# Denominators of a head in 8 rows of one tensor, one reciprocal per chunk, spread by shuffles

## The diff under test

The mask for the denominators gets a third axis: with the mask of half k, the sum of head r lands in 8 of the 16 columns of its head, the first 8 for half 0 and the last 8 for half 1. The maxima of half 0 are written to one tensor `den`, and those of half 1 are merged into it by a second maximum (the rows of the other half hold zero there). One reciprocal of 128x512 inverts both halves. A shuffle within groups of 32 partitions then spreads the 8 rows of a head to 16 rows of `rec`, once for each half, and the quotient reads `rec`. In the main loops shuffle 0 stands behind the low half of block 10, which waits for the reciprocal; shuffle 1 stands where the second reciprocal stood.

```diff
-    mask = (r // HD == c // HD).astype(np.float32)
+    mask = np.zeros((P, 1 + KE, PW), np.float32)
+    mask[:, 0] = r // HD == c // HD
+    for k in range(KE):
+        mask[:, 1 + k] = (c // HD == k) & (r // HD == c % HD // (HD // KE))
...
-                nc.vector.tensor_tensor(kvd[:].rearrange("p h s c -> p (h s) c"),
-                                        mask[:].rearrange("p (o c) -> p o c", o=1).to_broadcast([P, 2 * KE, PW]),
-                                        k_sum[:].rearrange("p h s o -> p (h s) o").to_broadcast([P, 2 * KE, PW]),
-                                        ALU.mult).then_inc(s_kvt, 1)
+                for h in range(KE):
+                    nc.vector.tensor_tensor(kvd[:, h, :, :], mask[:, 1 + h:2 + h, :].to_broadcast([P, 2, PW]),
+                                            k_sum[:, h, :, :].to_broadcast([P, 2, PW]), ALU.mult).then_inc(s_kvt, 1)
...
             def denominators(c, dens=wp):
 
                 dve.wait_ge(s_atp, c + 1)
-                for k in range(KE):
-                    for r0 in (0, P // 2):
-                        r1 = P // 2 - r0
-                        nc.vector.tensor_scalar(att[r0:r0 + P // 2, k, :], dens[k][r1:r1 + P // 2, :], EPS_DEN, None,
-                                                ALU.max).then_inc(s_den, 1)
-
-            def invert(c, k):
-                dve.wait_ge(s_den, c * G + 2 * k + 2)
-                nc.vector.reciprocal(att[:, k, :], att[:, k, :]).then_inc(s_rden, 1)
+                after(dve, s_rec, c * KE)
+                after(dve, s_att, c * KE)
+                for r0 in (0, P // 2):
+                    r1 = P // 2 - r0
+                    nc.vector.tensor_scalar(den[r0:r0 + P // 2, :], dens[0][r1:r1 + P // 2, :], EPS_DEN, None,
+                                            ALU.max).then_inc(s_den, 1)
+                for j, r0 in enumerate((0, P // 2)):
+                    r1 = P // 2 - r0
+                    dve.wait_ge(s_den, c * G + j + 1)
+                    nc.vector.scalar_tensor_tensor(out=den[r0:r0 + P // 2, :], in0=dens[1][r1:r1 + P // 2, :],
+                                                   scalar=EPS_DEN, in1=den[r0:r0 + P // 2, :],
+                                                   op0=ALU.max, op1=ALU.max).then_inc(s_den, 1)
+
+            def invert(c):
+                dve.wait_ge(s_den, c * G + G)
+                nc.vector.reciprocal(den[:], den[:]).then_inc(s_rden, 1)
+
+            def spread(k):
+
+                nc.vector.stream_shuffle(rec[:, k, :], den[:], [k * HD + r // HD * (HD // KE) for r in range(PW)]
+                                         ).then_inc(s_rec, 1)
 
             def quotients(c, k):
 
-                dve.wait_ge(s_rden, c * KE + k + 1)
-                nc.vector.tensor_tensor(att[:, k, :], yp[k][:], att[:, k, :], ALU.mult).then_inc(s_att, 1)
+                dve.wait_ge(s_rec, c * KE + k + 1)
+                nc.vector.tensor_tensor(att[:, k, :], yp[k][:], rec[:, k, :], ALU.mult).then_inc(s_att, 1)
...
-            def hidden(f, n):
+            def hidden(f, n, inverted=None):
+                if inverted is not None:
+                    dve.wait_ge(s_rden, inverted + 1)
                 dve.wait_ge(s_hh, f * 2 * KF + n + 1)
...
@@ -1349,9 +1374,10 @@
                 hidden(f, 9)
                 if attention:
                     denominators(c + 1)
-                    invert(c + 1, 0)
-                hidden(f, 10)
+                    invert(c + 1)
+                hidden(f, 10, inverted=c + 1 if attention else None)
                 if attention:
+                    spread(0)
                     quotients(c + 1, 0)
                 stats_x1(c)
                 if attention:
@@ -1359,7 +1385,7 @@
                 hidden(f, 11)
                 scale_shift(ln_2, c)
                 if attention:
-                    invert(c + 1, 1)
+                    spread(1)
                 hidden(f, 12)
                 if attention:
                     quotients(c + 1, 1)
```

More of the change, by code:

```diff
@@ L90, in build @@
         ident = sb("ident", [P, P])
-        mask = sb("mask", [P, PW])
+        mask = sb("mask", [P, 1 + KE, PW])
         pos_cols = sb("pos_cols", [P, NB, T, 2])
@@ L130, in build @@
         att = sb("att", [P, KE, CH])
+        den = sb("den", [P, CH])
+        rec = sb("rec", [P, KE, CH])
         att_hi = sb("att_hi", [P, KE, CH], F32R)
@@ L237, in build @@
         s_rden = sem("rden_ready")
+        s_rec = sem("rden_spread")
         s_att = sem("att_ready")
@@ L561, in _ @@
             late = [wp[0], wp[1], ffp[0], ffp[1]]
-            pe.wait_ge(s_kvt, 1 * 3)
+            pe.wait_ge(s_kvt, 1 * 4)
             scaled(0)
@@ L709, in _ @@
             both(NB - 3, True)
-            pe.wait_ge(s_kvt, 2 * 3)
+            pe.wait_ge(s_kvt, 2 * 4)
             with pe.Fori(NB - 2, NCH - 2) as f:
@@ L1067, in head_matrices @@
                     nc.vector.tensor_tensor(kvn[:, h, :, :], sums[:, :, 0:PW],
-                                            mask[:].rearrange("p (o c) -> p o c", o=1).to_broadcast([P, 2, PW]),
-                                            ALU.mult).then_inc(s_kvt, 1)
+                                            mask[:, 0:1, :].to_broadcast([P, 2, PW]), ALU.mult).then_inc(s_kvt, 1)
                 dve.wait_ge(s_sum, (b + 1) * KE)
-                nc.vector.tensor_tensor(kvd[:].rearrange("p h s c -> p (h s) c"),
-                                        mask[:].rearrange("p (o c) -> p o c", o=1).to_broadcast([P, 2 * KE, PW]),
-                                        k_sum[:].rearrange("p h s o -> p (h s) o").to_broadcast([P, 2 * KE, PW]),
-                                        ALU.mult).then_inc(s_kvt, 1)
+                for h in range(KE):
+                    nc.vector.tensor_tensor(kvd[:, h, :, :], mask[:, 1 + h:2 + h, :].to_broadcast([P, 2, PW]),
+                                            k_sum[:, h, :, :].to_broadcast([P, 2, PW]), ALU.mult).then_inc(s_kvt, 1)
             def q_cos(c, pos):
@@ L1227, in _ @@
             denominators(0, ffp)
-            invert(0, 0)
+            invert(0)
+            dve.wait_ge(s_rden, 1)
+            spread(0)
             quotients(0, 0)
-            invert(0, 1)
+            spread(1)
             split_att(0, 0)
@@ L1243, in _ @@
             split_x2(0)
-            invert(1, 0)
+            invert(1)
             for n in range(0, 8):
                 hidden(0, n)
+            dve.wait_ge(s_rden, 2)
+            spread(0)
             quotients(1, 0)
             q_cos(2, 2)
-            invert(1, 1)
+            spread(1)
             hidden(0, 8)
@@ L1263, in _ @@
             scale_shift(ln_o, 1)
-            invert(2, 0)
+            invert(2)
             hidden(0, 11)
+            dve.wait_ge(s_rden, 3)
+            spread(0)
             quotients(2, 0)
@@ L1271, in _ @@
             scale_shift(ln_2, 1)
-            invert(2, 1)
+            spread(1)
             hidden(0, 13)
@@ L1309, in both @@
                 denominators(c + 1)
-                invert(c + 1, 0)
-                hidden(f, 10)
+                invert(c + 1)
+                hidden(f, 10, inverted=c + 1)
+                spread(0)
                 quotients(c + 1, 0)
```

## The computation

```python
# x: (2, 4096, 256); 16 heads, hd = 16
q = relu(x @ Wq.T + bq); k = relu(x @ Wk.T + bk); v = x @ Wv.T + bv      # split into heads
q_ = concat([q * sin, q * cos]); k_ = concat([k * sin, k * cos])
kv = einsum('nld,nlm->ndm', k_, v)
z = 1.0 / maximum(einsum('nld,nd->nl', q_, k_.sum(axis=1)), 1e-4)        # one number per head and row
attn = einsum('nld,ndm->nlm', q_, kv) * z
x = x + layernorm(attn @ Wo.T + bo)       # with q, k, v taken from layernorm(x)
h = relu(s0 * (concat([xn, -xn]) @ w0)) * 2
h = relu(s1 * (h @ w1)) * 2
x = x + layernorm(s2 * (h @ w2))          # xn = layernorm(x)
```

## Where the time went without the edit

| what | value |
|---|---|
| time, median of 3 runs | 981.1 us (980.99 to 981.85) |
| profiled execution | 981.03 us, span 979.1 us |
| granted TensorE clock | 0.995 |
| TensorE (PE) busy | 955.5 us, 98% |
| VectorE (DVE) busy | 655.0 us, 67% |
| ScalarE (ACT) busy | 424.3 us, 43% |
| GpSimd (POOL) busy | 100.7 us, 10% |
| reciprocals of 128x512 | 32, of 3351 ns each |
| maxima of 64x512 | 64, of about 0.69 us each (56 of them from wp) |

### Profiler output for the unedited kernel

One profiled execution on the slowest core, in us unless ns is written; L12 is line 12 of the kernel. 1 busy time (PEld: TensorE's weight loads), 2 busy tenths in 40 slices (PEclk: granted clock), 3 DMA queues, 4 the chain that ended last, 5 costly groups with the idle time before them and its releaser, 6 DMA issues.

```text
span 979.1 us, 18337 instructions
## 1 busy us (share of the span) xinstructions
PE 955.5 (98%) x6901; PEld 564.3 (58%) x6901; DVE 655.0 (67%) x1418; ACT 424.3 (43%) x844; POOL 100.7 (10%) x126
## 2 busy tenths in 40 slices
PE   8999998999999999999999999999999999999997
PEld 5878654565656556565564646464645454545544
DVE  6897888558576694847658585858585858575333
ACT  4677554535344444344433333333334343434232
POOL 0110112002020110202002020201010101001000
PEclk9999999999999999999999999999999999999999
DMA  7112011120211202121110212111111121111010
GB/s 233 57 65 74 35 56 33 48 62 1 88 22 64 43 0 86 21 65 22 57 31 38 49 41 45 43 43 43 43 43 43 43 43 43 21 43 22 1 22 21
DMA packets 16867, 45.29 MB, mean 46 GB/s; under 512 B 3520, under 2 KB 6336, under 8 KB 16832
## 3 DMA queue, kind: packets, MB, share of 16 engines
q1 hardware_dynamic: 14672, 36.95, 11.4%
q0 software_dynamic: 2160, 7.87, 5.1%
HBM read 28.56 MB, written 16.25 MB: 46 GB/s over the span
## 4 chain that ended last, share of the span: by engine, by line
PE 83%; DVE 10%; issue 3%; ACT 2%; DMA 1%; DVEq 0%; ACTq 0%; SPq 0%
PE ffp L364 44%; PE wp L364 18%; PE yp L364 13%; PE yp L448 3%; DVE att L1096 2%; DVE att L1091 2%; PE acc L417 2%; PE wp L468 1%; DVE ln_stats L979 1%; PE wp L382 1%; DMA xa<-x 1%; DVE h_lo L974 1%; DVE att L1101 1%; ACT h_hi L784 1%; PE wp L448 0%
## 5 line engine op out<-in xcount | busy, mean ns | idle before, releaser
L364 PE MATMUL ffp<-h_hi,w 128*128 128x512 f16 x1024 | 388.8, 380 | 4.5 <-DVE h_lo L974 4.5
L364 PE MATMUL ffp<-h_lo,w 128*128 128x512 f16 x1024 | 388.1, 379 | 0.0
L974 DVE SCALAR_TENSOR_TENSOR h_lo<-ffp,h_hi 128x512 f16<-128x512 f32 x192 | 130.3, 681 | 222.8 <-ACT h_hi L784 222.8
L784 ACT ACTIVATE h_hi<-ffp 128x512 f16<-128x512 f32 x192 | 113.9, 593 | 271.8 <-PE ffp L364 271.7
L364 PEld LDWEIGHTS ffp<-h_hi,w 128*128 128x128 f16 x1024 | 100.1, 98 | 140.8 <-DVE h_lo L974 23.0
L364 PEld LDWEIGHTS ffp<-h_lo,w 128*128 128x128 f16 x1024 | 100.3, 98 | 111.1
L364 PE MATMUL yp<-w,h_hi 128*128 128x256 f16 x496 | 110.3, 273 | 0.0
L364 PE MATMUL yp<-w,h_lo 128*128 128x256 f16 x496 | 110.2, 273 | 0.0
L1096 DVE RECIPROCAL att<-att 128x512 f32<-128x512 f32 x32 | 107.2, 3351 | 0.4
L1422 POOL DMA_DIRECT2D out<-fo x15 | 13.4, 892 | 586.2 <-ACT fo L790 540.8
L1416 POOL TENSOR_TENSOR x1n<-ob,x1n 128x256 f32<-128x256 f32 x64 | 44.5, 723 | 153.2 <-ACT ob L733 153.2
(11 more groups left out here) (202 smaller groups left out, 1437.6 us busy)
## 6 DMA issues: line engine op xcount, KB each, us to landing
pos_rows<-pos_rows_in SPq DMA_DIRECT2D x16, 512.0 KB, 4.6
x1n<-x SPq DMA_DIRECT2D x16, 512.0 KB, 3.2
xa<-x SPq DMA_DIRECT2D x15, 512.0 KB, 3.3
out<-x1n SPq DMA_DIRECT2D x15, 512.0 KB, 5.1
out<-fo POOLq DMA_DIRECT2D x15, 512.0 KB, 5.3
h_hi<-k SPq DMA_DIRECT2D x2, 512.0 KB, 8.9
xa<-x SPq DMA_DIRECT2D x2, 256.0 KB, 2.9
qsc<-wkv_t SPq DMA_DIRECT2D x1, 512.0 KB, 4.9
```

Of the source, the lines that this page charges most:

```text
L364: return nc.tensor.matmul(dst, lhs, rhs, start=start, stop=stop)
L784: nc.scalar.activation(dst, hidden_bank(n)[:], ACT.Relu).then_inc(s_hh, 1)
L974: return nc.vector.scalar_tensor_tensor(out=dst, in0=src, scalar=scalar, in1=hi, op0=sign_op, op1=ALU.subtract)
```

## Expected

TensorE was taken to bound the kernel, busy for 955.5 of 979.1 us. The kernel before plus late-chunk costs minus returns, 981.1 + 6.5 - 1.6, gave 986.0 us, range 983.4 to 988.6.

## Measured

The edit cost 0.95% of the run time.

The changed kernel takes 990.34 us (median of 4, 989.48 to 991.9); the kernel before, run beside it, 981.05 us (median of 4, 980.75 to 981.85). The ratio is 1.0095, 95% interval 1.0078 to 1.0113: 9.3 us slower.

The account below looks back on a forecast made before the run.

Parts of the forecast that it names:

- The shuffle: In VectorE's line of each late chunk, shuffle 0 was forecast to add 0.6 us, from spacing between 128x512 operations.
- the hand-over: From 104 to 180 us, the dropped reciprocal stood in VectorE's line; some 1.3 us were forecast to come back.
- TensorE bounds, and the stretch from 200 to 510 us neither gains nor loses: TensorE is busy 955.5 of 979.1 us and waits for nothing between 200 and 510 us; the saving is worth nothing there.
- The cost of a late chunk: From 510 us on, shuffle 0 and added waits were forecast to cost 0.8 us per chunk, 6.5 us in eight.
- the quotient's wait for its end: In late chunks, the quotient waiting for the end of shuffle 0 was forecast to add about 0.1 us.
- The wait of block 10's low half for the reciprocal: In late chunks, this half, which started 0.08 us before the reciprocal ended, must wait for it: another 0.1 us.
- VectorE arrives there about 2 us earlier: In the hand-over, VectorE gains 3.35 - 0.7 - 0.7 = 2 us, then pays a shuffle again: some 1.3 us come back.
- The first output projection: About 0.4 us were forecast to come back at the first output projection.
- the masks: The masks take two operations instead of one, forecast to lose 0.1 us.
- The strongest way to the other side: Shuffles of half the estimated time with ends hidden, block 10 as before, 3 us returned in the hand-over: 980.5 us.

## Looking back

### Why the prediction was wrong

**The main cause.** The change put shuffle 0 of each of the last eight chunks into the one stretch where TensorE already waited for VectorE: reciprocal, low half of block 10, quotient, statistics, square root, low half of block 11. (TensorE may start a block only when the low half of the block two before it is there.) The reciprocal it removed stood behind that stretch, where VectorE had time to spare. With the shuffle and the quotient moved behind the low half of block 11, and nothing left out, the kernel took 980.2 us instead of 990.3, beside 981.1 us of the kernel before. With that shuffle cut from 512 columns to 8 in its place it took 985.1 us. The shuffle is the largest part, 0.78 us of the 1.22 us that each of these chunks lost; the rest is waits for semaphores that the change added in the same line. The direction and this mechanism were forecast; the time, 986.0 us with a range from 983.4 to 988.6, was not: the cost of a chunk was put too low, and time was expected back in the hand-over that did not come.

**TensorE bounds, and the stretch from 200 to 510 us neither gains nor loses: right.** TensorE waited for nothing there in both kernels, though VectorE had 1.6 us less to do per chunk on average (655.0 - 628.9 us, in 16).

**The cost of a late chunk, forecast as 0.8 us: wrong, it is 1.2 us (48.66 to 49.88 us).** All three parts were low or missing.

- The shuffle was put at 0.6 us, from the spacing of other 128x512 operations, and the quotient's wait for its end at 0.1. It adds 0.78 us: from the low half of block 10 to the statistics it is 1.99 us in the changed kernel and 1.21 us in the kernel before with only the wait for the reciprocal added. The shuffle itself runs 0.72 us, 0.76 us to the quotient. Cut to 8 columns, it took 0.57 us less per chunk. The Trainium skill, "VectorE: DVE Perf Modes", section on the perf-mode tiers, has about 2400 ns for a shuffle of 2048 elements in bf16 and puts f32 in the same tier, an estimated 0.6 us for 512 by proportion; the trace has 0.72 us.
- The wait of block 10's low half for the reciprocal was put at 0.1 us. Added alone to the kernel before, it made a late chunk 0.27 us longer: 0.20 us because two operations that overlapped by 0.08 us now stand 0.12 us apart, and 0.07 us between this operation and the quotient. The Trainium skill, "VectorE: DVE Perf Modes", section "The DRAIN you can't avoid", says that a semaphore after each of several chained copies cost nothing extra; for this pair the trace differs, by these 0.27 us.
- Two waits for semaphores that were long met, added behind the wait for the attention's result, were left out of the sum. They cost 0.16 us per chunk: moved ahead of that wait, the chunk took 49.72 us instead of 49.88, and the first maximum started as early as before.

Together 0.78 + 0.27 + 0.16 = 1.21 us, beside 1.22 us between the periods. In eight chunks the trace has 9.5 us where 6.5 were forecast (eight times 0.8 us are 6.4). In the last of the eight, where the counts of the waits are constants, the first maximum came no later than before and the period grew by 0.97 us (48.63 to 49.60).

**The hand-over, forecast to return 1.3 us: wrong, it returned nothing.** The trace shows it, and no run tested it apart. TensorE's two waits there, for the maxima of chunk 2 and for the low half xt_lo, came to 1.0 + 4.1 us in the kernel before and 0.5 + 4.6 us in the changed one, and 0.5 + 4.6 us again in three further kernels that kept this part of the change. The dropped reciprocal had stood in VectorE's line, but with it gone the next item was not VectorE's: the changed kernel's timeline has

```profile
148.24 0.89 DVE L1044 TENSOR_SCALAR k_f<-kv 128x256 f32<-128x256 f32 x4
149.96 0.69 DVE L1121 TENSOR_TENSOR att_lo<-att,att_hi 128x512 fp32r<-128x512 f32 x1 [0.84 <-ACT att_hi L780]
150.85 0.69 DVE L980 SCALAR_TENSOR_TENSOR h_lo<-ffp,h_hi 128x512 f16<-128x512 f32 x1 [0.19 <-ACT h_hi L790]
```

and ScalarE's in the same stretch

```profile
146.06 3.36 ACT L774 ACTIVATE v_f<-kv,pos_cols 128x264 f32<-128x264 f32 x8
149.32 0.61 ACT L780 ACTIVATE att_hi<-att 128x512 fp32r<-128x512 f32 x1
150.22 0.60 ACT L790 ACTIVATE h_hi<-ffp 128x512 f16<-128x512 f32 x1 [0.28 <-PE ffp L370]
```

VectorE finished early and then waited for ScalarE, whose eight scalings of v held until 149.4 us, and for TensorE's block 9. In the kernel before, that low half (the last of the three lines of VectorE) started at 151.29 us, so 0.44 us of the expected 2 came through, and the wait for the maxima fell from 1.0 to 0.5 us. Shuffle 0 of the next chunk then took it back: the low half xt_lo for which TensorE waits 4.6 us starts at 171.95 us, where it started at 171.89. In the kernel before:

```profile
151.29 0.68 DVE L974 SCALAR_TENSOR_TENSOR h_lo<-ffp,h_hi 128x512 f16<-128x512 f32 x1
...
171.89 1.28 DVE L1024 TENSOR_TENSOR xt_lo<-wp,xt_hi 128x512 fp32r<-128x512 f32 x2
```

In the changed kernel:

```profile
171.95 1.28 DVE L1030 TENSOR_TENSOR xt_lo<-wp,xt_hi 128x512 fp32r<-128x512 f32 x2
```

The step that failed is "VectorE arrives there about 2 us earlier": it followed one engine's line and did not ask which other engine comes next when that line gets shorter.

**The first output projection, forecast to return 0.4 us: about right, 0.3 us came.** It is read from TensorE's first product of the attention to the second product of the projection, in the kernel before

```profile
102.22 0.66 PE L448 MATMUL yp<-qsc,kvn 32*32 32x512 f32 x8 [0.84 <-DVE kvd L1071]
...
117.77 0.28 PE L364 MATMUL ffp<-wo_lo,att_hi 128*128 128x256 f32 x1
```

and in the changed one

```profile
102.67 0.66 PE L454 MATMUL yp<-qsc,kvn 32*32 32x512 f32 x8 [0.92 <-DVE kvd L1077]
...
117.92 0.28 PE L370 MATMUL ffp<-wo_lo,att_hi 128*128 128x256 f32 x1
```

These are 15.55 and 15.25 us; in three further kernels that kept this part of the change they are 15.25 to 15.33, and in the kernel before with only the wait for the reciprocal added, 15.55. TensorE's weight load for the projection waited 0.52 us for the second low half of the quotients in the kernel before, and for nothing in the changed kernel, where it follows the twelve products on zeros that stand ahead of it. So TensorE's own line became the bound. The total does not show the gain, since the changed kernel's execution was 0.45 us late at the first of the two products. The forecast 0.1 us for the masks is there: the wait for the masked tensor is 0.92 us instead of 0.84.

**The strongest way to the other side, shuffles of half the estimate and 3 us back in the hand-over: no part of it came.** The shuffle ran 0.72 us and not half of 0.6. With shuffle and quotient moved behind the low half of block 11, the kernel came out at 0.9989 of the kernel before (interval 0.998 to 0.9999), a gain that barely stands clear of the noise, by the place and not by a cheaper shuffle.

### What to carry to other kernels

A saving counts where it stands: an operation removed behind the low half that TensorE awaits gave nothing, and 0.78 us added ahead of it was paid eight times in full. Before splitting a costly operation into a shared one and cheap followers, find in each stage the item that another engine waits for, and put the followers behind it. Where a line is already late, count its waits too: two met ones and one on the operation just ahead made 0.43 of the 1.22 us. And where a line gets shorter, take the next engine's arrival as the bound of the gain.

### What the runs showed of the hardware

- A wait on the VectorE operation just ahead is not free. Without it the next 128x512 operation started 0.08 us before the reciprocal's recorded end; with it 0.12 us after, and the period grew by 0.27 us (one execution, the same in seven chunks). In the last late chunk, which stands outside the loop and has a constant count in place of one held in a register, the start moved by 0.11 us instead of 0.20.
- Two waits on semaphores already met, against counts held in registers, took 0.16 us behind a wait that was not met, and nothing visible ahead of it. Where the counts were constants (the last late chunk, 49.60 us), they cost nothing visible, and moving them ahead brought no gain (49.70 us).
- A shuffle of 128x512 in f32 ran 0.72 us (716 to 740 ns in 32 cases), one of 128x8 0.16 us.
